# Gated delta-rule layer: keys left raw and lengths multiplied in later, three convolution steps on ScalarE and GpSimd, the other sequence's last layer moved up

### Which function is being tuned?

```python
# delta layer: 16 heads, 4 key/value groups, head size 128, input x (256 tokens, 256 wide)
qkv = silu(causal_depthwise_conv(x @ qkv_w.T, conv_w))       # 4 taps, 3072 channels
q, k, v = split(qkv)                                          # 16, 4 and 4 heads
q, k = l2norm(q) / sqrt(128), l2norm(k)                       # x / sqrt(sum x*x + 1e-6)
alpha = exp(log_sigmoid(x @ gk_w.T) / 16); beta = sigmoid(x @ b_w.T)
def step(S, t):                                               # for each token, each head
    S = S * alpha_t
    delta = (v_t - k_t @ S) * beta_t
    S = S + outer(k_t, delta)
    return S, q_t @ S
o = o * rsqrt(mean(o * o) + 1e-5) * out_norm_w * silu(x @ g_w.T)
x = x + o @ o_w.T
# last layer: 688 inner channels, weights looked up in a table of 16
x = x + (silu(n @ gate.T) * (n @ up.T)) @ down.T              # n = layernorm(x)
```

### What was edited?

Keys stay raw: the silu writes them to `kT`, and the transposition back after the normalisation is gone. Their lengths are multiplied into what is made of them: -1/length squared into the similarities, by group, 1/length into scores, delta and the decay of the state, the length into v. Convolution step 3 moves on VectorE behind the first matrix operations and step 4 behind the product with beta; steps 5, 6 and 7 leave VectorE: ScalarE makes three tap products for each, GpSimd adds them up. The first two tiles of the last layer of the other sequence move ahead of the values' transposition, its products to inversion steps 1, 3, 8, 13, 18 and 23 (from 5, 8, 11, 14, 17, 20), and without such a sequence two gates are opened there instead. The last gate's matmul now waits for the end of the inversion and not for the store of its result; the first decays (`decays(0)`) stand after the gates.

```diff
-    prev_gate = [v_raw[:, i, :] for i in range(2)]
-    prev_hT = [v_raw[:, 2 + i, :] for i in range(2)]
-    prev_step = {5 + 3 * n: n for n in range(FTILES)}
+    prev_gate = [slot(1, 2 * SEQ)[:, i * SEQ:(i + 1) * SEQ] for i in range(2)]
+    prev_hT = [slot(3, 2 * SEQ)[:, i * SEQ:(i + 1) * SEQ] for i in range(2)]
+    prev_step = {1: 0, 3: 1, 8: 2, 13: 3, 18: 4, 23: 5}
+    v_tok_bank = [banks[4], banks[5]]
+    early_gates = 2 if prev_out is not None else 4
...
     def projected(s):
         if s < 2:
-            return k_raw[:, 2 * s:2 * s + 2, :]
+            return kT[:, 2 * s:2 * s + 2, :]
...
+    pool_steps = (5, 6, 7)
...
+            pool.wait_ge(rnorm_ready, 2 * c + 1)
+            pool.tensor_tensor(norm_k[:, c, :], k_eps[:, c, :], rnorm_k[:, c, :], ALU.mult).then_inc(rnorm_ready, 1)
...
+        def convolve_beside_inverse(s):
+
+            pool.wait_ge(conv_first, 2 * (s + 1))
+            for tap in range(TAPS - 1):
+                back = TAPS - 1 - tap
+                pool.wait_ge(taps_ready, (TAPS - 1) * pool_steps.index(s) + tap + 1)
+
+                pool.wait_ge(conv_step, CONV_OPS * s + 2 * tap)
+                y = conv[s % 2][:, :, back:SEQ]
+                pool.tensor_tensor(y, y, tap_product(s, tap)[:, :, 0:SEQ - back], ALU.add).then_inc(conv_step, 2)
+
         pool.memset(t_inv[0], 0.0).then_inc(t_zeroed, 1)
-        decayed_kk(0)
+        for s in pool_steps:
+            convolve_beside_inverse(s)
         for part in range(2):
             pool.wait_ge(inv_part[part], inv_steps[part])
         pool.memset(t_inv[1], 0.0).then_inc(t_zeroed, 1)
+        decayed_kk(0)
...
-                mm = pe.transpose(banks[5 + c][:, g * P:(g + 1) * P], k_raw[:, g, chunk(c)], C["ident"])
+                mm = pe.transpose(banks[5 + c][:, g * P:(g + 1) * P], kT[:, g, chunk(c)], C["ident"])
             mm.then_inc(k_tok_mm, 1)
-        open_gate(1)
-        project(3)
-        for c in range(NT):
-            pe.wait_ge(kn_ready, c + 1)
-            for g in range(DKV):
-                mm = pe.transpose(banks[5 + c][:, g * P:(g + 1) * P], kn[c][:, g, :], C["ident"])
-            mm.then_inc(kT_mm, 1)
-        for c in range(NT):
-            pe.wait_ge(kT_ready, c + 1)
-            for g in range(DKV):
-                mm = pe.matmul(banks[5 + c][:, g * P:(g + 1) * P], kT[:, g, chunk(c)], kT[:, g, chunk(c)],
-                               start=True, stop=True)
-            mm.then_inc(kk_mm, 1)
-        project(4)
-        project(5)
-        pe.wait_ge(silu_g_ready, 2)
-        decays(0)
-        pe.wait_ge(silu_done, 8)
         pe.wait_ge(bgT_ready, 1)
         for c in range(NT):
             for g in range(DKV):
-                mm = pe.transpose(banks[4 if c == 0 else 7][:, g * P:(g + 1) * P], v_raw[:, g, chunk(c)], C["ident"])
-            mm.then_inc(v_tok_mm, 1)
-        project(6)
-
+                mm = pe.matmul(kk_bank[c][:, g * P:(g + 1) * P], kT[:, g, chunk(c)], kT[:, g, chunk(c)],
+                               start=True, stop=True)
+            mm.then_inc(kk_mm, 1)
+        project(3)
+        pe.wait_ge(kk_ready, 1)
+        open_gate(1)
...
-        pe.wait_ge(v_ready, NT)
+        project(4)
         pe.wait_ge(kk_ready, NT)
-        pe.wait_ge(gamma_ready, 1)
         if has_prev:
             prev_up(0)
+            prev_up(1)
+        for n in range(2, early_gates):
+            open_gate(n)
+        pe.wait_ge(silu_done, 8)
+        pe.wait_ge(kn_ready, 1)
+        pe.wait_ge(silu_g_ready, 2)
+        for c in range(NT):
+            for g in range(DKV):
+                mm = pe.transpose(v_tok_bank[c][:, g * P:(g + 1) * P], v_raw[:, g, chunk(c)], C["ident"])
+            mm.then_inc(v_tok_mm, 1)
+        project(5)
+        project(6)
+        pe.wait_ge(v_ready, NT)
+        if has_prev:
             for n in range(FTILES):
-                if n + 1 < FTILES:
-                    prev_up(n + 1)
                 prev_down(n)
-        for n in range(2, len(units)):
-            if n == len(units) - 1:
+                if n + 2 < FTILES:
+                    prev_up(n + 2)
+        for n in range(early_gates, len(units)):
+            if n == 5:
                 project(7)
-                scores(0)
-                transpose_queries(0)
-                if has_prev:
-                    pe.wait_ge(prev_done, NT)
-                keep_busy(pe, C, banks[4], 8)
-                pe.wait_ge(u_stored, 16)
-            elif n > 2:
-
-                pe.wait_ge(inv_part[0], inv_steps[0] * (n - 2) // 5)
+            pe.wait_ge(inv_part[0], inv_steps[0] * (n - 2) // 5)
             pe.wait_ge(silu_g_ready, n - 1)
             open_gate(n)
+        scores(0)
+        transpose_queries(0)
+        if has_prev:
+            pe.wait_ge(prev_done, NT)
+        decays(0)
+        keep_busy(pe, C, banks[4], 8)
...
+            if s in pool_steps:
+                if s == 6:
+                    act.wait_ge(sys_step, 5)
+                for tap in range(TAPS - 1):
+                    for i, tile in enumerate(step_tiles[s]):
+                        last = act.activation(tap_product(s, tap)[:, i, :], banks[2 + s % 2][:, i * SEQ:(i + 1) * SEQ],
+                                              ACT.Copy, scale=C["conv_w"][:, tile, tap:tap + 1])
+                    last.then_inc(taps_ready, 1)
...
+        act.activation(kn0, bank4(banks[5]), ACT.Copy).then_inc(kn_ready, 1)
         open_gate(0)
-        open_gate(1)
         masked_decays(0)
         conv_start(3)
-        for c in range(NT):
-            act.wait_ge(kT_mm, c + 1)
-            act.activation(kT[:, :, chunk(c)], bank4(banks[5 + c]), ACT.Copy).then_inc(kT_ready, 1)
         conv_silu(2)
-        conv_silu(3)
-        conv_start(4)
-        conv_start(5)
+        open_gate(1)
         act.wait_ge(c_mm, 1)
         act.activation(flat(decay), banks[1][:, 64:64 + 2 * DH], ACT.Exp).then_inc(decay_ready, 1)
         act.wait_ge(sys_step, 3)
         act.activation(sys_d, sys_d, ACT.Exp).then_inc(sys_exp, 1)
-        decay_exp(0)
-        masked_decays(1)
-        for c in range(NT):
-            act.wait_ge(v_tok_mm, c + 1)
-            act.activation(flat(v_tok[:, c, :, :]), banks[4 if c == 0 else 7], ACT.Copy).then_inc(v_ready, 1)
-        conv_silu(4)
-        conv_start(6)
-        for n in range(FTILES if has_prev else 0):
+        conv_start(4)
+        conv_silu(3)
+
+        def prev_silu(n):
             rows = min(P, FI - n * P)
             act.wait_ge(prev_up_mm, n + 1)
             if n >= 2:
                 act.wait_ge(prev_hT_ready, n - 1)
             act.activation(prev_gate[n % 2][0:rows], banks[6 + n % 2][0:rows, 0:SEQ], ACT.Silu).then_inc(prev_gate_ready, 1)
-        for n in range(2, len(units)):
-            if n == len(units) - 1:
+
+        if has_prev:
+            prev_silu(0)
+            prev_silu(1)
+        for n in range(2, early_gates):
+            open_gate(n)
+        conv_start(5)
+        act.wait_ge(rnorm_ready, 2 * NT)
+        for c in range(NT):
+            act.wait_ge(v_tok_mm, c + 1)
+            for g in range(DKV):
+                last = act.activation(v_tok[:, c, g, :], v_tok_bank[c][:, g * P:(g + 1) * P], ACT.Copy,
+                                      scale=norm_k[:, c, g:g + 1])
+            last.then_inc(v_ready, 1)
+        conv_silu(4)
+        conv_start(6)
+        for n in range(2, FTILES if has_prev else 0):
+            prev_silu(n)
+        for n in range(early_gates, len(units)):
+            if n == 5:
                 conv_silu(5)
                 conv_start(7)
-                q_squares(0)
+            if n == 6:
+                conv_silu(6)
             open_gate(n)
-        conv_silu(6)
         conv_silu(7)
+        decay_exp(0)
+        q_squares(0)
+        masked_decays(1)
         conv_start(8)
...
-            act.activation(flat(delta), banks[6], ACT.Copy).then_inc(delta_ready, 1)
+            act.activation(flat(delta), banks[6], ACT.Copy, scale=rnorm_k[:, c, g:g + 1]).then_inc(delta_ready, 1)
...
-            dve.tensor_tensor(probsT[f % 2], bank4(banks[1]), gamma, ALU.mult).then_inc(probs_ready, 1)
+            g, c = units[f]
+            dve.wait_ge(rnorm_ready, 2 * NT)
+            dve.scalar_tensor_tensor(probsT[f % 2], bank4(banks[1]), rnorm_k[:, c, g:g + 1], gamma,
+                                     ALU.mult, ALU.mult).then_inc(probs_ready, 1)
...
         convolve(2)
         for c in range(NT):
-            dve.wait_ge(rnorm_ready, c + 1)
-            dve.tensor_tensor(kn[c], bank4(banks[5 + c]), per_head(rnorm_k[:, c, :]), ALU.mult).then_inc(kn_ready, 1)
-        convolve(3)
-        for c in range(NT):
+            dve.wait_ge(sum_k_ready, DKV * (c + 1))
+            dve.tensor_scalar(neg_rk2[:, c, :], sum_k[:, c, :], -1.0, -L2_EPS, ALU.mult, ALU.add).then_inc(k_scale, 1)
+            dve.wait_ge(k_scale, 2 * c + 1)
+            dve.reciprocal(neg_rk2[:, c, :], neg_rk2[:, c, :]).then_inc(k_scale, 1)
+            dve.wait_ge(k_scale, 2 * c + 2)
```

(40 more changed lines are left out.)

### What did one profiled run look like?

One profiled execution on the slowest core, in us unless ns is written; L12 is line 12 of the kernel. 1 busy time (PEld: TensorE's weight loads), 2 busy tenths in 40 slices (PEclk: granted clock), 3 DMA queues, 4 the chain that ended last, 5 costly groups with the idle time before them and its releaser, 6 DMA issues. The chain is left out here.

```text
span 569.2 us, 11161 instructions; the slowest of 8 cores (560.7 to 569.2 us)
## 1 busy us (share of the span) xinstructions
PE 484.9 (85%) x3852; PEld 353.3 (62%) x3852; DVE 416.8 (73%) x1197; ACT 319.9 (56%) x954; POOL 116.6 (20%) x127
## 2 busy tenths in 40 slices
PE   5586797898777899998897978987789999998897
PEld 2355575695462457686665756964675567777665
DVE  2785696785679878888877956866799588996521
ACT  1142794494853358776557933738642578685521
POOL 3000200580210012432410005812100032234100
PEclk9787999799987799999999997999889999999999
DMA  7874697300010200000000000000100200000000
GB/s 170 181 167 104 161 315 209 103 2 0 6 47 0 62 14 1 2 20 2 2 1 0 3 2 0 1 2 4 48 0 37 56 2 2 2 1 3 1 0 18
DMA packets 29847, 24.94 MB, mean 44 GB/s; under 512 B 17440, under 2 KB 28000, under 8 KB 29024
## 3 DMA queue, kind: packets, MB, share of 16 engines
q1 hardware_dynamic: 27408, 22.33, 15.2%
q10 hardware_dynamic: 2384, 1.90, 1.1%
HBM read 21.23 MB, written 3.00 MB: 43 GB/s over the span
## 5 line engine op out<-in xcount | busy, mean ns | idle before, releaser
L250 PE MATMUL bank<-lut_one_hot,lut_diag 128*32 128x344 bf16 (+1 forms) x648 | 29.8, 349 | 13.6 <-DVE lut_one_hot L275 12.9
L1260 POOL TENSOR_TENSOR work<-work,neg_half 128x4 f32<-128x4 f32 x16 | 16.5, 1031 | 112.0 <-DVE work L2018 112.0
L1365 PE MATMUL bank<-g_w,work 128*128 128x512 f32 x56 | 31.4, 700 | 9.3 <-DVE work L1928 5.8
L1928 DVE TENSOR_TENSOR work<-work 128x110 f32<-128x110 f32 (+20 forms) x236 | 38.5, 246 | 0.1
L325 PE MATMUL bank<-ident 128*128 128x512 bf16 x147 | 35.9, 380 | 0.0
L250 PEld LDWEIGHTS bank<-lut_one_hot,lut_diag 128*32 128x32 bf16 x648 | 22.2, 113 | 21.4 <-issue 15.0
L275 DVE TENSOR_SCALAR lut_one_hot<-lut_index_bf,lut_values 128x2752 bf16<-128x2752 bf16 (+1 forms) x28 | 22.3, 854 | 15.9 <-DMA lut_index_bf<-scratch_index 14.9
L1776 DVE SCALAR_TENSOR_TENSOR work<-bank,conv_w,work 128x253 f32<-128x253 f32 (+2 forms) x72 | 29.3, 474 | 6.0 <-ACT work L1593 6.0
L1776 DVE SCALAR_TENSOR_TENSOR work<-psum_scores,conv_w,work 128x253 f32<-128x253 f32 (+2 forms) x72 | 29.1, 474 | 3.4 <-ACT work L1593 3.3
L1491 PE MATMUL bank<-o_w,work 128*128 128x256 f32 x128 | 30.5, 381 | 0.8 <-ACT work L1716 0.8
L1229 POOL TENSOR_TENSOR work<-work 128x512 f32<-128x512 f32 x16 | 21.5, 1342 | 45.3 <-ACT work L1636 45.3
(11 more groups left out here) (282 smaller groups left out, 1310.6 us busy)
## 6 DMA issues: line engine op xcount, KB each, us to landing
qkv_w<-in_qkv_wT SPq DMA_DIRECT2D x1, 3072.0 KB, 24.1
lut_index_bf<-scratch_index SPq DMA_DIRECT2D x16, 172.0 KB, 4.5
gate_up<-in_gate_up SPq DMA_DIRECT2D x1, 2304.0 KB, 13.6
g_w<-in_g_wT SPq DMA_DIRECT2D x1, 2048.0 KB, 26.5
o_w<-in_o_wT SPq DMA_DIRECT2D x1, 2048.0 KB, 16.2
lut_index_bf<-scratch_index SPq DMA_DIRECT2D x12, 128.0 KB, 3.3
down<-in_down SPq DMA_DIRECT2D x1, 1152.0 KB, 16.6
work<-scratch_kk SPq DMA_DIRECT2D x8, 128.0 KB, 2.6
```

The lines of the kernel that those rows point to most:

```text
L250: mm = pe.matmul(out, diag[:, v, part, :], hot[:, (PASSES * c + v) % HOTS, a:b], start=(v == 0 and part == 0), stop=(v == PASSES - 1 and p ...
L1365: mm = pe.matmul(gate_bank[n], w["xnT"][:, k, chunk(c)], C["g_w"][:, k, g * 512:(g + 1) * 512], start=(k == 0), stop=(k == KD - 1))
L1928: dve.tensor_tensor(out, a, b, op).then_inc(inv_part[part], 1)
```

### What were the times without the change?

| | us |
|---|---|
| median of 3 runs (571.12 to 573.1) | 571.94 |
| profiled execution's own time | 570.97 |
| its span, core 3, slowest of 8 (560.7 to 569.2) | 569.2 |
| PE / PEld / DVE / ACT / POOL busy | 484.9 / 353.3 / 416.8 / 319.9 / 116.6 |
| first sequence, 150 to 172 us: DVE / ACT / POOL busy, of 22.0 | 14.53 / 16.12 / 4.29 |
| first sequence, 172 to 192 us: DVE / ACT / PE busy, of 20.0 | 19.89 / 4.34 / 14.17 |
| second sequence, 415.4 to 438.4 us: DVE / ACT / PE busy, of 23.0 | 22.30 / 5.79 / 22.95 |
| second sequence, 438.4 to 450.7 us: DVE / ACT / PE busy, of 12.3 | 7.21 / 7.27 / 12.30 |
| DVE, one convolution step (six additions) | 2.43 |
| DVE, one operation on all block matrices, 128x1024 f32 | 1.22 |
| DVE, the running sum of gates and the limit (min) that follows | 0.21, 0.69 |
| POOL, product of 128x512 f32 (L1229), mean of 16 | 1.342 |

### Faster or slower?

Change in run time: +2.0%.

The changed kernel is slower: 584.90 us against 572.52 us, ratio 1.0201, 95% interval 1.0126 to 1.0277. Forecast were 566.0 us and a gain. All times here are medians of all runs; ratios and intervals leave out runs in which the cores of one die ran longer at a lower granted clock. All eight cores tell the same story. The table gives the medians over the eight cores of one profiled execution of each kernel, in us; within a sequence the stretches follow each other, from the first VectorE operation on the gates to the first join by TensorE.

What follows compares the result with a forecast made beforehand. The prediction took each sequence as a chain of VectorE preparation, inversion, DRAM trip and TensorE join, the second's end being TensorE's. It summed 571.9 - 6.0 + 0.2 to about 566 us, 8 times in 10 between 560.5 and 570.0.

Steps and rivals of the forecast that it cites:

- Preparation of the first sequence: First sequence, VectorE ahead of the inversion: gates' load lands last, about 155.5, so the inversion starts near 165, about 7 us earlier.
- The convolution steps taken off VectorE behind the inversion: First sequence, after the inversion: no gain, since the first transposition waits for blocks from DRAM some 6.7 us after they are finished.
- One us off the gain of the first sequence: First sequence: 1 us subtracted for disturbance and for the later decays and last gate.
- The way to the other side: Both inversions: nine GpSimd additions slow each by 4 to 5 us, plus the second sequence's stall; near 575; slower 0.06.
- 6.5 us won in the preparation: Second sequence: the same 6.5 us come out of the preparation, but TensorE sets the end, so nothing is expected.
- The stall at the third product: Second sequence, product at inversion step 8: VectorE probably stalls some 4 us, as ScalarE has other work ahead of its silu.
- the gates would start no later than before: Second sequence, TensorE: the gates start near 432 again, as against 432.18 before.
- the last product is closer to the end of the inversion: Second sequence: the last layer's last product moves three inversion steps back, about 2 us.
- the later `decays(0)`: Second sequence: the decays, 0.8 us, now stand in the gates' row on TensorE.
- The sum: Whole kernel: 571.9 - 6.0 + 0.2 = about 566 us.
- 18 us of TensorE work from the gates to the join: Second sequence: TensorE works without a gap from the gates at 432.18 to the join at 450.23, 18.05 us.

### Why was the prediction wrong?

The forecast said 566 us against 572, and slower was given 6 in 100. Measured: 584.9 us.

**Main cause.** GpSimd's nine additions per sequence, the new home of three convolution steps, run beside VectorE's inversion, and the two engines exclude each other. The inversion of the first sequence grew from 19.02 to 27.64 us: each addition held up one of its 118 operations, from 0.21 to 0.28 us up to 1.11 to 1.34. Cutting the additions to 8 columns a tile took the inversion back to 19.27 us and the kernel to 573.0 us (ratio 1.0009 where the change has 1.0201). Nine such additions put alone into the kernel before, with nothing waiting for them, made its inversion 26.65 us and the kernel 3.4 per cent slower, of which 2.6 lie in the stretches with the inversions. The Trainium skill, SBUF — State Buffer, section "Who interferes with whom", says that a VectorE instruction with two inputs in SBUF contends with a GpSimd instruction that reads SBUF. The trace agrees: both the inversion and the additions are products or sums of two SBUF operands, and the operation of VectorE that an addition holds up takes over 1.1 us.

**Second cause.** The last layer's products at inversion steps 1, 3, 8, 13, 18 and 23 in place of 5, 8, 11, 14, 17 and 20. Putting only the old steps back gave 576.0 us (ratio 1.0063), 6.2 us less in the second sequence. With the additions cut to 8 columns and the old steps together the kernel takes 564.9 us (ratio 0.9836), but it then leaves out most taps of three steps. With the three steps back on VectorE and the old product steps it computes everything and is level with the kernel before (575.1 us, ratio 1.0019).

**Third cost.** ScalarE's tap products for the three steps make VectorE wait 3.3 to 5.7 us before the third product of the last layer in the second sequence. With the steps back on VectorE and the new product steps kept, no wait there was longer than 1.1 us.

Point by point:

- *Preparation of the first sequence about 7 us shorter, bound last by the gates' load.* Right in kind: 32.20 to 26.62 us in the median of the cores, 34.2 to 26.6 on the core that was read, and VectorE waits 2.10 us for that load.
- *The convolution steps taken off VectorE behind the inversion bring nothing, as they lay under the trip through DRAM.* Right: 9.23 us before, 9.18 after, and the transposition still waits for the blocks.
- *One us off the gain of the first sequence, for disturbance and for the later decays and last gate.* This step failed. That term was 8.6 us. The way to the other side, which the forecast named but held unlikely, put 4 to 5 us on each sequence's inversion: too small for the first, too large for the second (2.7 us in the inversion's own operations, as most of the additions fell into a standstill of VectorE or behind the inversion). Its price came from a bad witness in the kernel before: a product of GpSimd that took 1.82 us where such products take 1.34 on average, beside these rows of VectorE (start, duration, operation):

```profile
167.19 1.23 DVE L1915 TENSOR_TENSOR work<-work 128x1024 f32<-128x1024 f32 x1 [1.75 <-ACT work L1690]
168.34 2.42 DVE L1776 SCALAR_TENSOR_TENSOR work<-bank,conv_w,work 128x253 f32<-128x253 f32 x6
```

GpSimd's product started at 167.73, with VectorE's operation already running, and VectorE's kept its usual length; only GpSimd waited. Behind it came convolution additions, which take one operand from PSUM, and they kept their 2.42 us beside the rest of the product. That row showed who waits when VectorE comes first, and the forecast read it as a mild slowing by half a microsecond. In the chain of 118 short operations, VectorE pays for each addition that gets in between, about 0.9 to 1.1 us.
- *Second sequence: 6.5 us won in the preparation, all given back.* The first part was right (7.3 us); but 13.1 us were lost again, not 6.5. The stall at the third product was foreseen with its reason (ScalarE's tap products and scaled values ahead of its silu) at 4 us and came at 5.6. What failed is that the gates would start no later than before, and that TensorE's work behind them would keep its length. Inversion and stall together cost 6.8 us, of which 2.7 are longer operations, and behind it the tail grew by 6.3 us. On one core that is 2.1 us by which the last product is closer to the end of the inversion, as the forecast had it, and 4.2 us more from the product to the join. Of these, 3.3 go with the granted clock, which was 0.86 of full speed over that stretch and 1.00 before: it was at half of full speed, 1.2 GHz and not 2.4, in the rows behind the last product, for which TensorE had waited 2.79 us, and three gates took 7.66 us there against 5.42 with the old steps and short additions. The rest, 0.9 us, fits the later `decays(0)`, foreseen at 0.8. The clock was not foreseen. It goes with the product steps: full on all eight cores of the kernel before and of two kernels with the old steps (short additions, or three convolution steps back on VectorE), and 0.78 to 0.92 on all eight of the three kernels with the new ones. With the old steps and the full additions two of the four cores compared had the full clock and two 0.92.
- *The sum.* It adds 0.2 us for the second sequence, a term that the forecast takes from no row; what the second sequence lost was 6.1 us from the gates' first operation to the join.
- *18 us of TensorE work from the gates to the join.* The forecast took this as fixed. It had been measured at full clock on an engine that did not wait; once products came later, TensorE waited and then worked at a lower level.

What stays open: what raw keys bring with every step left where it was. With the steps on VectorE and old product steps the kernel was level (575.1 us, 1.0019), but there the new order of the values' transposition made VectorE wait 4.2 us. Whether the last product's place or the wider spacing of all six (five steps apart where it was three) makes TensorE wait was not separated, and no run held the clock fixed. How GpSimd's additions would do beside other work, or started after the inversion, was not tried.

### What carries over to other kernels?

Before moving work to GpSimd to run beside a VectorE chain, look at where both take their operands: with two SBUF inputs on both sides they took turns here, and the chain paid 0.9 to 1.1 us for each addition of 1.1 to 1.3. An idle engine is only free if what it would share is free as well; a single pair of overlapping rows is no price until it is known which of the two started first. And small work put into a long chain at fixed steps should be placed by the engine that has to follow it: here six products spread wider, the last of them three steps later, cost 6 us.

### What did the runs show of the hardware?

GpSimd can be kept waiting very long by a dense chain. The fourth addition was in flight for 10.96 us, during 55 operations of VectorE, where the others took 1.08 to 1.34; with additions of only 16 columns, the same one took 7.22 us on one core where its neighbours took 0.22 to 0.34 us. The Trainium skill, SBUF — State Buffer, section "SBUF: two separate sides", describes an exclusive lock, taken by whoever starts first and held for the whole instruction. That one operation of VectorE stretches by nearly the length of an addition agrees; a wait across 54 whole operations goes beyond one instruction, and here the measurement decides. One thing the rows show may bear on it: an operation of the inversion lasts 246 ns on average in the profile of the kernel before, but a new one begins every 161 ns (118 in 19.02 us), so the next has started before the last has ended. That this is the reason is not shown, and it does not say why the first three additions got in at once. In the other order, nine additions back to back took 9.99 us in all, 1.03 to 1.09 each, and left VectorE 19 operations in that time, of which nine were held up.
